# Sections of three products, first and last product in halves, turns at sections' ends: a four-layer graph kernel

## What was changed

Sections in the stages of the powers hold up to three products instead of two, and each section has its own list of folds, in groups; `pt_sb` has three buffers instead of two. The first product and the last one are cut into two halves of the nodes, with their loads, copies, folds, chains and stores. The turns of the vector engine come after the normalisations of a section, except the first, and are spread over other sections. Some weights move into buffers used later.

```diff
+ROWS_T = 3
 SECTIONS = [
-    [(MEAN, 3), (LINEAR, 0)], [(LINEAR, 1), (LINEAR, 2)],
...
-    [(CHEB2, 3), (CONV, 0)], [(CONV, 1), (MEAN, 4)],
-    [(CONV, 2), (MEAN, 5)], [(CONV, 3), (MEAN, 6)],
-    [(MEAN, 7), (LINEAR, 4)], [(LINEAR, 5), (LINEAR, 6)],
...
-    [(CHEB2, 7), (CONV, 4)], [(CONV, 5), (CONV, 6)], [(CONV, 7)],
+    ([(MEAN, 3), (LINEAR, 0)], [[(MEAN, 3), (LINEAR, 0)]]),
+    ([(LINEAR, 1), (LINEAR, 2)], [[(LINEAR, 1), (LINEAR, 2)]]),
+    ([(LINEAR, 3), (CHEB0, 0)], [[(LINEAR, 3)]]),
+    ([(CHEB0, 1), (CHEB0, 2)], [[(CHEB0, 0), (CHEB0, 1), (CHEB0, 2)]]),
+    ([(CHEB0, 3), (CHEB1, 0), (CHEB1, 1)], [[(CHEB0, 3), (CHEB1, 0), (CHEB1, 1)]]),
+    ([(CHEB2, 0), (CHEB1, 2), (CHEB1, 3)], [[(CHEB1, 2), (CHEB1, 3), (CHEB2, 0)]]),
+    ([(CHEB2, 1), (CHEB2, 2), (CHEB2, 3)], [[(CHEB2, 1), (CHEB2, 2)], [(CHEB2, 3)]]),
+    ([(CONV, 0), (MEAN, 4), (CONV, 1)], [[(CONV, 0), (CONV, 1)], [(MEAN, 4)]]),
+    ([(CONV, 2), (MEAN, 5)], [[(CONV, 2), (MEAN, 5)]]),
+    ([(CONV, 3), (MEAN, 6)], [[(CONV, 3), (MEAN, 6)]]),
+    ([(MEAN, 7), (LINEAR, 4)], [[(MEAN, 7), (LINEAR, 4)]]),
...
+    ([(CHEB2, 7), (CONV, 4)], [[(CONV, 4), (CHEB2, 7)]]),
+    ([(CONV, 5), (CONV, 6)], [[(CONV, 5), (CONV, 6)]]),
 ]
+LAST = (CONV, 7)
-JOBS_IN = [0, 0, 2, 6, 6, 6, 4, 0, 2, 3, 3] + [0] * 12
+JOBS_IN = [0, 1, 1, 4, 7, 6, 5, 2, 3, 3] + [0] * 9
...
+            def first_product(h):
+                pe.wait_ge(centred_done, 1)
+                pe.wait_ge(at_by_act, 2 * h + 2)
+                half = slice(h * nodes // 2, (h + 1) * nodes // 2)
                 for c in range(tiles):
+                    if c == tiles // 2:
+                        pe.wait_ge(at_by_dve, 2 * h + 2)
+                    for g in range(2):
+                        last = nc.tensor.matmul(pt[0][g * feat:(g + 1) * feat, half], centred[0][:, g * tiles + c, :],
+                                                at[0][:, g, c, half], ...)
...
-            keep_busy(14)
-            turn_half(0, 0)
-            turn_half(0, 1)
-            keep_busy(10)
-            turn_half(1, 0)
-            turn_half(1, 1)
-            product(MEAN, 0)
+            keep_busy(16)
+            for job in range(2):
+                turn_first(job)
+            keep_busy(2)
+            for job in range(2, 4):
+                turn_first(job)
+            keep_busy(6)
+            for job in range(4, 6):
+                turn_first(job)
+            first_product(0)
+            for job in range(6, 8):
+                turn_first(job)
+            first_product(1)
...
+            for h in range(2):
+                last_product(*LAST, h)
+            for h in range(2):
+                last_fold(*LAST, h)
...
+            for n, (products, fold_groups) in enumerate(SECTIONS):
                 jobs = JOBS[n]
-                for step in order:
...
-                for job in jobs[:1]:
-                    turn(job)
-                for step in norms:
-                    sum_squares(*step)
-                for job in jobs[1:3]:
-                    turn(job)
-                for step in norms:
-                    normalise(*step)
-                for job in jobs[3:]:
+                for fold_group in fold_groups:
...
+                    for step in norms:
+                        sum_squares(*step)
...
+                    if fold_group is fold_groups[0]:
+                        for job in jobs[:1]:
+                            turn(job)
+                    for step in norms:
+                        normalise(*step)
+                for job in jobs[1:]:
                     turn(job)
...
+            for h in range(2):
+                last_root(*LAST, h)
```

More of the change, by code:

```diff
@@ L33 @@
-    [(CHEB2, 4), (CHEB1, 7)], [(CHEB2, 5), (CHEB2, 6)],
-    [(CHEB2, 7), (CONV, 4)], [(CONV, 5), (CONV, 6)], [(CONV, 7)],
-]
[L36 to L44, removed]
+    ([(MEAN, 3), (LINEAR, 0)], [[(MEAN, 3), (LINEAR, 0)]]),
+    ([(LINEAR, 1), (LINEAR, 2)], [[(LINEAR, 1), (LINEAR, 2)]]),
@@ new lines @@
+    ([(CONV, 3), (MEAN, 6)], [[(CONV, 3), (MEAN, 6)]]),
+    ([(MEAN, 7), (LINEAR, 4)], [[(MEAN, 7), (LINEAR, 4)]]),
+    ([(LINEAR, 5), (LINEAR, 6)], [[(LINEAR, 5), (LINEAR, 6)]]),
+    ([(LINEAR, 7), (CHEB0, 4)], [[(LINEAR, 7)]]),
+    ([(CHEB0, 5), (CHEB0, 6)], [[(CHEB0, 4), (CHEB0, 5), (CHEB0, 6)]]),
+    ([(CHEB0, 7), (CHEB1, 4), (CHEB1, 5)], [[(CHEB0, 7), (CHEB1, 4), (CHEB1, 5)]]),
+    ([(CHEB2, 4), (CHEB1, 6), (CHEB1, 7)], [[(CHEB1, 6), (CHEB1, 7), (CHEB2, 4)]]),
+    ([(CHEB2, 5), (CHEB2, 6)], [[(CHEB2, 5), (CHEB2, 6)]]),
@@ L45, with folds_of @@
+    ([(CHEB2, 7), (CONV, 4)], [[(CONV, 4), (CHEB2, 7)]]),
+    ([(CONV, 5), (CONV, 6)], [[(CONV, 5), (CONV, 6)]]),
+]
+LAST = (CONV, 7)
+PRODUCTS = FIRST + [step for products, _ in SECTIONS for step in products] + [LAST]
+def folds_of(fold_groups):
+    return [step for fold_group in fold_groups for step in fold_group]
+FOLDED = FIRST + [step for _, fold_groups in SECTIONS for step in folds_of(fold_groups)] + [LAST]
 NORM_STEPS = [step for step in FOLDED if step[0] in NORMS]
@@ L47, with uses_in @@
 BIAS_STEPS = [step for step in FOLDED if step[0] in (LINEAR, CHEB2)]
-POWER_STEPS = [step for step in PRODUCTS if step[0] in (CHEB0, CHEB1)]
-LINEAR_STEPS = [step for step in PRODUCTS if step[0] == LINEAR]
+POWER_STEPS = [step for step in FOLDED if step[0] in (CHEB0, CHEB1)]
+LINEAR_STEPS = [step for step in FOLDED if step[0] == LINEAR]
 COPIED_STEPS = [step for step in PRODUCTS if step[0] != CHEB2]
 STACKED = []
[L54 to L58, removed]
+for section_products, section_groups in SECTIONS:
+    STACKED += [step for step in section_products if step[0] == CHEB2]
+    STACKED += [("x", q) for s, q in folds_of(section_groups) if s == CHEB0]
+    STACKED += [step for step in folds_of(section_groups) if step[0] in (CHEB0, CHEB1)]
 EARLY = 32
-JOBS_IN = [0, 0, 2, 6, 6, 6, 4, 0, 2, 3, 3] + [0] * 12
+JOBS_IN = [0, 1, 1, 4, 7, 6, 5, 2, 3, 3] + [0] * 9
 JOBS = [list(range(EARLY + sum(JOBS_IN[:k]), EARLY + sum(JOBS_IN[:k + 1]))) for k in range(len(SECTIONS))]
 CENTRE_IN = {4: 4, 5: 5, 6: 6, 7: 7}
-def uses_in(section):
-    uses = [("mix", q) for s, q in section if s == CHEB2]
-    for step in fold_order(section):
+def uses_in(products, folds):
+    uses = [("mix", q) for s, q in products if s == CHEB2]
+    for step in folds:
         uses += [("x", step[1])] if step[0] == CHEB0 else []
@@ L79 @@
 USES += [("job", job) for job in range(24, EARLY)] + [(MEAN, 2)]
-for section in SECTIONS:
-    USES += uses_in(section)
+for section_products, section_groups in SECTIONS:
+    USES += uses_in(section_products, folds_of(section_groups))
+USES += [("half", 0), ("half", 1)]
 def resnorm_kernel(nc, x, adj, w1, w2, b2, w3, b3, out):
@@ L126, in resnorm_kernel @@
         square = [sb(f"square{k}", [P, rows, feat + 1]) for k in range(2)]
-        pt_sb = [sb(f"pt_sb{k}", [P, nodes]) for k in range(2)]
+        pt_sb = [sb(f"pt_sb{k}", [P, nodes]) for k in range(ROWS_T)]
         first_two = [[sb(f"first_two{k}_{g}", [P, nodes]) for g in range(2)] for k in range(SLOTS)]
@@ L234, in y_before, with first_place, half_of, half_cols @@
             return max((norm_count(*step) for step in upto if step[1] % 2 == q % 2), default=0)
+        def first_place(job):
+            return job // 4, job // 2 % 2, 2 * (job % 2)
+        def half_of(t, h):
+            return graphs_of(t)[:, :, 2 * h:2 * h + 2, :]
+        def half_cols(t, q, h):
+            return cols_of(t, q).rearrange("p (g t) -> p g t", g=2)[:, :, 2 * h:2 * h + 2]
+        def half_bank(b):
+            return b[:, 0:nodes // 2].rearrange("p (t g f) -> p g t f", g=2, f=feat)
         def load_count(b):
@@ L243, in pt_of, with rows_t_of @@
         def pt_of(s, q):
-            return PRODUCTS.index((s, q)) % 2
+            return pt[PRODUCTS.index((s, q)) % 2]
+        def rows_t_of(s, q):
+            return pt_sb[PRODUCTS.index((s, q)) % ROWS_T]
         def by_dve(job):
-            return job >= EARLY or job % rows in (2, 5)
+            return job >= EARLY or job % rows in ((1, 3, 5, 7) if job < rows else (2, 5))
         def act_jobs(job):
@@ L349, in load_a @@
                     if before * tiles < EARLY:
-                        sp.wait_ge(bank_filled, fill_count(("job", before * tiles + tiles - 1)))
+                        last_job = (5, 7)[before] if before < 2 else before * tiles + tiles - 1
+                        sp.wait_ge(bank_filled, fill_count(("job", last_job)))
                     else:
@@ L372, in _ @@
                 sp.dma_start(a_rows[b][:, 0:half, :], a_view[b, :, 0:half, :]).then_inc(a_first_half[b], 16)
+            load_x(0)
+            for b in range(2):
                 sp.dma_start(a_rows[b][:, half:tiles, :], a_view[b, :, half:tiles, :]).then_inc(a_loaded[b], 16)
-                if b == 0:
-                    load_x(0)
             load_a(2)
@@ L386, in _ @@
                 load_a(b)
-            load_x(4)
+            for q in (4, 5, 6):
+                load_x(q)
             load_a(11)
```

(203 more changed lines are left out.)

30 lines of the change are left out of this document (15 added, 15 removed).

## What the kernel has to compute

```
x = ln(x + (adj / max(rowsum(adj), 1)) @ x)                  # MEAN
x = ln(x + (adj @ x) @ W1.T)                                 # LINEAR
L = I - d[:,None] * adj * d[None,:],  d = rowsum(adj)**-0.5
x = ln(x + sum_k T_k(L) @ x @ W2[k] + b2)   # k = 0..3: CHEB0, CHEB1, CHEB2 apply adj
x = ln(x + adj @ (x @ W3) + b3)                              # CONV
```

## Baseline

| what | value |
|---|---|
| median of the runs | 255.54 us |
| profiled execution, its own time | 255.54 us |
| its span in the trace | 253.6 us |
| tensor engine, matrix products | 241.3 us busy (95%) |
| tensor engine, weight loads (overlapping) | 111.1 us (44%) |
| vector engine | 156.0 us (62%) |
| scalar engine | 103.3 us (41%) |
| GpSimd | 107.4 us (42%) |
| DMA | 21.46 MB, mean 85 GB/s |
| granted clock of the tensor engine, mean | 0.992 |

### Its profile

One profiled execution on the slowest core, in us unless ns is written; L12 is line 12 of the kernel. 1 busy time (PEld: TensorE's weight loads), 2 busy tenths in 40 slices (PEclk: granted clock), 3 DMA queues, 4 the chain that ended last, 5 costly groups with the idle time before them and its releaser, 6 DMA issues.

```text
span 253.6 us, 3546 instructions
## 1 busy us (share of the span) xinstructions
PE 241.3 (95%) x1329; PEld 111.1 (44%) x1329; DVE 156.0 (62%) x256; ACT 103.3 (41%) x178; POOL 107.4 (42%) x97
## 2 busy tenths in 40 slices
PE   7899999999999999999999999999999999999970
PEld 6765673454444243333444344444434333334430
DVE  0436786767858998956969996667402205066462
ACT  2443574331575461543312222324557435333130
POOL 1420489299730000408256357699500002253752
PEclk9999999999999999999999999999999999999996
DMA  6999799300107999900010111000000000000112
GB/s 231 398 365 352 234 179 215 58 3 1 41 0 163 209 207 215 162 0 0 0 44 1 41 41 44 0 0 3 0 0 1 3 0 0 0 3 0 41 44 83
DMA packets 22960, 21.46 MB, mean 85 GB/s; under 512 B 1056, under 2 KB 21600, under 8 KB 22176
## 3 DMA queue, kind: packets, MB, share of 16 engines
q1 hardware_dynamic: 22688, 20.98, 32.8%
q0 software_dynamic: 256, 0.26, 0.3%
HBM read 19.14 MB, written 2.10 MB: 84 GB/s over the span
## 4 chain that ended last, share of the span: by engine, by line
PE 89%; ACT 4%; issue 2%; DMA 2%; POOL 1%; DVE 1%; POOLq 1%
PE pt L457 65%; PE ring L464 5%; PE ring L415 4%; PE ring L478 4%; PE ring L520 3%; PE ring L516 3%; PE ring L473 2%; PE ring L427 2%; PE ring L488 2%; DMA a_rows<-in_adj_dram 2%; ACT at L566 1%; POOL rstd L855 1%; ACT pt_sb L596 1%; ACT pt_sb L574 1%; POOLq L104 1%
## 5 line engine op out<-in xcount | busy, mean ns | idle before, releaser
L855 POOL TENSOR_TENSOR rstd<-var_eps,minus_half 128x8 f32<-128x8 f32 x32 | 52.2, 1644 | 125.1 <-DVE var_eps L727 125.1
L457 PE MATMUL pt<-at,z 128*64 128x512 f32 x384 | 85.4, 595 | 0.0
L457 PE MATMUL pt<-at,xf 128*64 128x512 f32 x256 | 57.5, 594 | 0.0
L574 ACT ACTIVATE pt_sb<-pt 128x512 f32<-128x512 f32 x40 | 23.9, 596 | 76.6 <-PE pt L457 76.4
L457 PEld LDWEIGHTS pt<-at,z 128*64 128x64 f32 x384 | 26.5, 137 | 50.0 <-issue 50.0
L735 DVE TENSOR_TENSOR xf<-y,rstd 128x512 f32<-128x512 f32 x32 | 25.8, 806 | 26.2 <-POOL rstd L855 26.2
L600 ACT ACTIVATE square<-y 128x512 f32<-128x512 f32 x32 | 20.2, 631 | 39.2 <-DVE y L722 26.9
L678 DVE STREAM_TRANSPOSE at<-a_rows 128x512 f32<-128x512 f32 x32 | 34.0, 1109 | 0.0
L457 PEld LDWEIGHTS pt<-at,xf 128*64 128x64 f32 x256 | 18.0, 137 | 32.1 <-issue 31.8
L457 PE MATMUL pt<-at,centred 128*64 128x512 f32 x128 | 29.1, 595 | 2.0 <-ACT at L566 1.5
L745 DVE TENSOR_TENSOR z<-ring,inv_sum 128x512 f32<-128x512 f32 x16 | 10.8, 688 | 30.6 <-PE ring L464 30.5
(11 more groups left out here) (73 smaller groups left out, 215.2 us busy)
## 6 DMA issues: line engine op xcount, KB each, us to landing
a_rows<-in_adj_dram SPq DMA_DIRECT2D x32, 256.0 KB, 6.7
a_rows<-in_adj_dram SPq DMA_DIRECT2D x6, 1024.0 KB, 7.6
a_rows<-in_adj_dram SPq DMA_DIRECT2D x4, 512.0 KB, 5.6
centred<-in_x_dram SPq DMA_DIRECT2D x8, 256.0 KB, 7.1
out_dram<-xf SPq DMA_DIRECT2D x8, 256.0 KB, 2.1
w_sb<-in_L_gnn_weight_dram POOLq DMA_DIRECT2D x2, 64.0 KB, 6.3
b_sb<-in_L_gnn_bias_dram POOLq DMA_DIRECT2D x2, 32.0 KB, 6.5
w_rows<-in_L_gnn_W_dram POOLq DMA_DIRECT2D x2, 16.0 KB, 5.4
```

Source lines behind the costliest of these rows:

```text
L457: last = nc.tensor.matmul(pt[n % 2][g * feat:(g + 1) * feat, :], source[:, g * tiles + c, :], at[q % AT_SLOTS][:, g, c, :], start=(c == 0) ...
L574: nc.scalar.activation(pt_sb[n % 2][:, :], pt[n % 2][:, :], ACT.Copy).then_inc(pt_copied, 1)
L855: nc.gpsimd.tensor_tensor(cols_of(rstd, q), cols_of(var_eps, q), minus_half[:, :], ALU.pow)\
```

## A guess before measuring

The prediction took the tensor engine as the bound, busy for 241.3 of 253.6 us. It summed 255.5 - 5 (gains) + 9.8 (wait of MEAN 7) = 260.3 us and predicted 260.5 us, range 257.5 to 263.0.

## Measured

New time over old: 1.0875, so slower.

The change made the kernel slower: 278.18 us (277.20 to 278.57) against 255.60 us (the median of four runs by now), a ratio of 1.0875 with a 95% interval of 1.0844 to 1.0906. That is 22.6 us more, where 5 us more was forecast.

The account below looks back on a forecast made before the run.

Parts of the forecast that it names:

- The tensor engine is the bound, so each wait counts in full: Whole kernel: tensor engine busy for 241.3 of 253.6 us, so work taken off its stream and waits put in count fully.
- MEAN 7 waits for turns that stand behind two normalisations, 9.8 us: Section of CONV 3 and MEAN 6: pair 7's last three turns follow its normalisations; the tensor engine stands for 9.8 us.
- The other side that was named: At MEAN 7: vector engine gets to the turns sooner, wait about 3 us, time 253.5 us; faster was given 0.12.
- One wait only: Whole kernel: the only wait added in the sum was the 9.8 us before MEAN 7.
- gains that were put at 5 us: Two ends and sections: first product 2 us, end 2.5 us, fewer sections 0.5 us net, taken off 255.5 us.
- The tensor engine may start slowly behind the wait: After the wait of MEAN 7: possible slow start; from idle, 14 small transposes took 3.25 us; no size put on it.
- First product 2 us sooner: Kernel start: first product, begun with half the nodes, ends about 2 us before the earlier 15.7 us.
- End 2.5 us shorter: Kernel end: serial chain of some 9 us behind the last product, done in halves with a shorter root, loses 2.5 us.
- Fewer sections, 0.5 us net: Section count: three fewer sections and two more narrow folds give 0.5 us net.

## Afterwards

### Why the prediction was right about the direction and wrong about the size

**The main cause.** The change made the vector engine, which is busy for 57% of the span, the engine that sets the pace from 116 to 170 us: one unbroken chain of its own work, of squares and of GpSimd's roots, at the end of which the product MEAN 7 waits 11.55 us for the last turn of pair 7. MEAN 7 started at 170.33 us in the kernel after. In the kernel before it started 22.5 us sooner:

```profile
147.87 3.65 PE L457 MATMUL pt<-at,centred 128*64 128x512 f32 x16
```

From that start to the end of the span the two kernels take about the same, 105.7 us before and 105.9 us after, so that the end of this chain carries the 22.6 us that were measured. On the tensor engine the loss shows as the wait of MEAN 7, two waits for copies (3.7 and 3.0 us) in the same stretch, and about 7.4 us of slow work behind the three waits. That is 25.7 us, 3.1 us more than was measured; by subtraction, this is what the rest of the change gained.

Three things made the chain long, and each undone alone, in one run each, gave back 7 to 8 us of the 278.2 us: the last three turns stand right ahead of the product that needs them (271.0 us with them one section earlier), two sections have a second group of folds that waits for its own squares and roots (270.3 us without these groups), and turns stand behind the wait for the roots and not in it (270.6 us with two more of each section moved back into it). A fourth adds to it: turns were put into late sections while the vector engine stood idle earlier. With the first two undone the kernel took 262.4 us, with five turns also moved into idle sections 258.2 us, and with the turns in the wait for the roots too 253.7 us, a ratio of 0.9936 to the kernel before. So the lateness of the vector engine is the whole loss: without it the rest of the change, with its first and last product in halves and its sections of three products in the stages of CHEB0 and CHEB1, is 1.9 us faster than the kernel before.

**The tensor engine is the bound, so each wait counts in full: right in principle.** But not each wait by itself. With the scalar engine's squares moved behind the next copies, so that CONV 1 had nothing left to wait for, the kernel took 277.3 us: waits of 9.2 us turned up at later folds, and MEAN 7 started at 170.1 us, nearly as in the change. In this stretch only the end of the chain counts.

**MEAN 7 waits for turns that stand behind two normalisations, 9.8 us: right mechanism, mis-sized.** The wait was 11.55 us. The sum took the vector engine to be level with the tensor engine as the section begins, as in the kernel before. It was 2 us behind (the residual started at 160.35 us on a fold that was done by 158.3). From that residual to the last turn it took 9.8 us, so the section itself was priced closely. The other side that was named, a vector engine that comes to its turns sooner, was the wrong way round.

**One wait only: this step failed.** The forecast looked for the product that waits for a moved turn and stopped there; it put the vector engine's chain ahead of that section, and the other waits that come of it, at nothing. Of the 17.9 us between its sum of 260.3 us and the measured 278.2 us, 6.7 us are the two waits for copies, 7.4 us the slow work behind the three waits, and 1.8 us the longer wait of MEAN 7; the other 2 us are gains that were put at 5 us and came to 3.1 us. The second groups, which send a normalisation behind another one's roots on the vector engine, and hold the next section's copies behind a square on the scalar engine, were not priced at all; without them the kernel was 7.9 us faster. The copy of CONV 0 shows how a copy is held: its product was done by 120.8 us, and the copy came at 127.35 us, right behind a square that waited for the vector engine until 126.81 us. Timeline of the scalar engine, kernel after:

```profile
126.81 0.63 ACT L692 ACTIVATE square<-y 128x512 f32<-128x512 f32 x1 [6.97 <-DVE y L841]
127.35 1.06 ACT L666 ACTIVATE pt_sb<-pt 128x512 f32<-128x512 f32 x2
```

The Trainium skill, page "TensorE: Matmul & The Clock Gate", section "Architectural detail: the array is 16× 32×32, not 1× 128×128", calls the queues of the scalar and the vector engine strictly first in, first out. The trace agrees with that, in this pair of rows.

**The tensor engine may start slowly behind the wait: named, not put into the sum.** It cost about 7.4 us over three waits. Rows show it at two speeds: the product behind the long wait took 6.31 us at a mean granted clock of 0.57 of full speed, near the lower of the clock's two levels (1.2 and 2.4 GHz), the next one 3.61 us at 1.00. By the Trainium skill, page "TensorE: Matmul & The Clock Gate", section "What's actually happening", the engine's clock goes down to half when it has been idle and up when it works. The trace agrees, with 0.57 behind 11.55 us of idle time. Not every wait costs so much: with two more turns of each section moved into the wait for the roots, the product behind a wait of 3.4 us took 3.65 us at a granted clock of 1.00.

**First product 2 us sooner: failed.** Its second half ended at 16.4 us, 0.6 us later than the whole product did before. Timeline of the tensor engine at the start, kernel after:

```profile
7.86 1.23 PE L460 MATMUL ring<-ident,a_rows 128*128 128x128 f32 x8 [1.42 <-DMA a_rows<-in_adj_dram]
...
11.02 1.95 PE L473 MATMUL pt<-at,centred 128*64 128x256 f32 x16
12.89 1.23 PE L460 MATMUL ring<-ident,a_rows 128*128 128x128 f32 x8
14.42 1.95 PE L473 MATMUL pt<-at,centred 128*64 128x256 f32 x16 [0.30 <-ACT at L657]
```

The halves of the first graph, which used to keep the engine at work from 4.8 to 8.1 us, now stand on both sides of the second graph's first half, and the engine waits 1.42 us for that one. From 7.86 us on it has 8.5 us of work in order, in which the two half products take 3.9 us together against 3.65.

**End 2.5 us shorter: nearly.** From the last product's end to the span's end it was 9.0 us before (244.6 to 253.6) and is 7.1 us now (269.1 to 276.2). The tail of the kernel after:

```profile
268.91 1.31 PE L623 MATMUL ring<-fold,pt_sb 128*64 128x128 f32 x16
271.10 2.36 POOL L1057 TENSOR_TENSOR rstd<-var_eps,minus_half 128x4 f32<-128x4 f32 x2 [0.81 <-DVE var_eps L928]
273.50 0.43 DVE L933 TENSOR_TENSOR xf<-y,rstd 128x256 f32<-128x256 f32 x1 [0.55 <-POOL rstd L1057]
```

The two roots of half the columns take 1.19 us each in the mean, not half of 1.64 us.

**Fewer sections, 0.5 us net: too small, by subtraction.** The run of 253.7 us, with no wait of the tensor engine left that comes of the vector engine's lateness, gained 1.9 us in all. Its tail gave 1.8 us of that, its first product ended 0.9 us later than before, and two waits of 0.6 us for a power cost 1.2 us, so some 2 us of gain are left for the stages between. This was not run alone. The two waits are the price of starting CHEB2 0 and CHEB2 4 right behind the section that folds CHEB1 0 and CHEB1 4, whose powers they need.

### What to carry to other kernels

An engine at 57% can still be the bound for 54 us: when the order of work changes, write down for each helper engine, section by section, when it begins and ends against the engine that it feeds, and carry a lateness on into the next section. A wait of the main engine tells where the lateness came out, not where it arose; if such a wait is taken away and the end stays, it was a shadow. Work that nothing needs soon belongs into the time in which an engine waits for another (here the 0.9 to 1.8 us for a root), at the earliest place with room, and not ahead of its own deadline.

### What the runs showed of the hardware

The scaling on the vector engine takes 0.69 us (the median of 31); beside the bias sum of GpSimd (1.27 us) it took 1.75 us. Timeline of both, kernel after:

```profile
123.07 1.27 POOL L1023 TENSOR_TENSOR z<-xf,b_sb 128x512 f32<-128x512 f32 x1
123.14 1.75 DVE L854 TENSOR_TENSOR xf<-y,rstd 128x512 f32<-128x512 f32 x1 [0.91 <-POOL rstd L1003]
```

The Trainium skill, page "GPSIMD Engine Reference", section "Specifications", states that GpSimd shares its interfaces to SBUF with the vector engine, with contention for vector instructions of two SBUF inputs. The scaling is one, and the trace agrees, at a cost of 1.06 us in this pair of rows; of the 31 scalings of full width in the trace, four took 1.52 to 1.75 us.

Cutting the tail's root in half saved little: 1.64 us for 8 columns, 1.19 us for 4 (the mean of two).
